# Weights laid out ahead, doubled maxima in other steps, and first maxima from the high parts alone

## What was changed

The weights and biases are laid out in DRAM in the form in which they are used (turned, k and q each doubled), so that the transposes and copies in the kernel go, and the biases come in one transfer. The order of the first loads changes with that. In the table of early maxima, the last maximum of chunk 1 is taken in step 5, and those of chunk 2 in steps 6 to 10; steps with two maxima are now 5, 7, 9, 10 and 13 (before 8, 9, 11, 14 and 16). The eight maxima of the first chunk use only the high parts of q and k (64 rows of contraction instead of 128), so they no longer wait for the low part of k, whose second half VectorE now makes after the first four maxima. The row of the first two tiles' maxima is turned into a work bank, and the projection q1 goes behind the two first score tiles.

```diff
@@ -32,7 +32,7 @@
 IDENTITY_MADE = 2
 SETUP_MADE = 14
 
-WARM_UP = (10, 4)
+WARM_UP = 10
 
 FIRST = ["k0", "q0", "k1", "q1"]
 
@@ -45,9 +45,9 @@
 
 
 EARLY = 18
-EARLY_MAXES = {0: (1, 1, 1), 1: (1, 2, 1), 2: (1, 3, 1), 3: (1, 4, 1), 4: (1, 5, 1), 5: (1, 6, 1), 6: (1, 7, 1),
-               7: (2, 0, 1), 8: (2, 1, 2), 9: (2, 3, 2), 10: (2, 5, 1), 11: (2, 6, 2),
-               12: (3, 0, 1), 13: (3, 1, 1), 14: (3, 2, 2), 15: (3, 4, 1), 16: (3, 5, 2), 17: (3, 7, 1)}
+EARLY_MAXES = {0: (1, 1, 1), 1: (1, 2, 1), 2: (1, 3, 1), 3: (1, 4, 1), 4: (1, 5, 1), 5: (1, 6, 2),
+               6: (2, 0, 1), 7: (2, 1, 2), 8: (2, 3, 1), 9: (2, 4, 2), 10: (2, 6, 2),
+               11: (3, 0, 1), 12: (3, 1, 1), 13: (3, 2, 2), 14: (3, 4, 1), 15: (3, 5, 1), 16: (3, 6, 1), 17: (3, 7, 1)}
 
 MAX_TURNS = {0: ("mt", 0, 1), 4: ("mt", 1, 0), 8: ("mt", 1, 1)}
 QK_STEPS, FIRST_QK_STEPS = (7, 11), (10, 13)
...
@@ -163,17 +163,15 @@
 
         identity = sbuf("identity", [128, 128], fp32)
         identity_r = sbuf("identity_r", [128, 128], fp32r)
-        w_qk = sbuf("w_qk", [2 * HEAD, CHANNELS], fp32)
-        w_v = sbuf("w_v", [CHANNELS, CHANNELS], fp32)
+        w_v_plain = sbuf("w_v_plain", [CHANNELS, CHANNELS], fp32)
         w_qk_t = sbuf("w_qk_t", [CHANNELS, 2 * HEAD], fp32)
         w_qk_hi = sbuf("w_qk_hi", [CHANNELS, 2 * HEAD], fp32r)
         w_qk_lo = sbuf("w_qk_lo", [CHANNELS, 2 * HEAD], fp32r)
         w_v_t = sbuf("w_v_t", [CHANNELS, CHANNELS], fp32)
-        w_kk_t = sbuf("w_kk_t", [CHANNELS, 2, HEAD], fp32)
-        w_qq_t = sbuf("w_qq_t", [CHANNELS, 2, HEAD], fp32)
-        b_qk = sbuf("b_qk", [2 * HEAD, 1], fp32)
-        b_kk = sbuf("b_kk", [2 * HEAD, 1], fp32)
-        b_qq = sbuf("b_qq", [2 * HEAD, 1], fp32)
+        w_kk_t = sbuf("w_kk_t", [CHANNELS, 2 * HEAD], fp32)
+        w_qq_t = sbuf("w_qq_t", [CHANNELS, 2 * HEAD], fp32)
+        all_biases = sbuf("all_biases", [2 * HEAD, 3], fp32)
+        b_kk, b_qq, b_qk = (all_biases[:, i:i + 1] for i in range(3))
         exp_of_identity = sbuf("exp_of_identity", [128, 1], fp32)
         b_v = sbuf("b_v", [128, CHANNELS], fp32)
         gamma_col = sbuf("gamma_col", [128, 1], fp32)
...
@@ -383,14 +380,10 @@
                 sp.dma_start(out[c // HALVES][:, quarter(c % HALVES)], y_sb[:, c % HALVES]).then_inc(y_stored[c % HALVES], 16)
 
             sp.dma_start(x_sb[:, 0, chunk(0)], x_dram[0][:, chunk(0)]).then_inc(first_x_loaded[0], 16)
-            for half in range(2):
-                sp.dma_start(b_kk[half * HEAD:(half + 1) * HEAD, :],
-                             bk.rearrange("(p a) -> p a", a=1)).then_inc(biases_loaded, 16)
-            for half in range(2):
-                sp.dma_start(b_qq[half * HEAD:(half + 1) * HEAD, :],
-                             bq.rearrange("(p a) -> p a", a=1)).then_inc(biases_loaded, 16)
+            sp.dma_start(all_biases[:, :], biases).then_inc(biases_loaded, 16)
             sp.dma_start(x_sb[:, 0, chunk(1)], x_dram[0][:, chunk(1)]).then_inc(first_x_loaded[1], 16)
-            sp.dma_start(w_v[:, :], Wv).then_inc(rest_loaded, 16)
+            sp.dma_start(w_v_plain[:, :], w_turned[3]).then_inc(rest_loaded, 16)
+            sp.dma_start(w_qk_t[:, :], w_turned[2]).then_inc(w_qk_loaded, 16)
             sp.dma_start(b_v[:, :], bv.rearrange("(a c) -> a c", a=1).broadcast_to([128, CHANNELS])).then_inc(rest_loaded, 16)
             sp.dma_start(gamma_col[:, :], gamma.rearrange("(p a) -> p a", a=1).broadcast_to([128, 1])).then_inc(rest_loaded, 16)
             load_x(1)
@@ -483,7 +476,7 @@
                 bias = gamma_bv[:, :].rearrange("p (a c) -> p a c", a=1).broadcast_to([TILE, CHUNK_TILES, CHANNELS])
                 pool.tensor_tensor(place, place, bias, ALU.add).then_inc(with_bias_done, 1)
 
-            pool.wait_ge(w_ready, 3)
+            pool.wait_ge(w_qk_loaded, 16)
             pool.tensor_scalar(w_qk_hi[:, :], w_qk_t[:, :], 0.0, 1.0, ALU.add, ALU.mult).then_inc(w_split, 1)
             pool.wait_ge(w_split, 1)
             pool.tensor_tensor(w_qk_lo[:, :], w_qk_t[:, :], w_qk_hi[:, :], ALU.subtract).then_inc(w_split, 1)
@@ -533,6 +526,7 @@
 
             def project_qk(n, h, place):
                 if n == 1:
+                    pe.wait_ge(w_qk_loaded, 16)
                     wait_x(pe, n)
                     last = pe.matmul(place, w_qk_t[:, :], image(n)[:, chunk(h)], start=True, stop=True)
                 else:
@@ -638,52 +632,49 @@
                     pe.transpose(place[:, 0:128], identity[:, :], identity[:, :])
 
             pe.wait_ge(pool_setup, IDENTITY_MADE)
-            keep_busy(WARM_UP[0], sums[:, 0])
-            pe.wait_ge(w_qk_loaded, 2 * 16)
-            pe.transpose(bank(0)[:, 0:128], w_qk[:, :], identity[:, :]).then_inc(w_turned, 1)
-            keep_busy(WARM_UP[1], sums[:, 0])
+            keep_busy(WARM_UP, sums[:, 0])
 
             def project_first(name):
                 h = int(name[1])
                 place = scores[:, h] if name[0] == "k" else bank(1 - h)
                 pe.wait_ge(first_x_loaded[h], 16)
-                pe.matmul(place, (w_kk_t if name[0] == "k" else w_qq_t)[:, :].rearrange("c a m -> c (a m)"),
+                pe.matmul(place, (w_kk_t if name[0] == "k" else w_qq_t)[:, :],
                           x_sb[:, 0, chunk(h)], start=True, stop=True).then_inc(first_done, 1)
 
             for name in FIRST[:3]:
-                pe.wait_ge(w_ready, 1 if name[0] == "k" else 3)
+                pe.wait_ge(w_kk_loaded if name[0] == "k" else w_qq_loaded, 16)
                 project_first(name)
             def first_max(n):
                 t, h = FIRST_ORDER[n]
                 if n >= CHUNK_TILES:
 
                     pe.wait_ge(neg_max_done, n - CHUNK_TILES + 1)
-                max_scores(0, t, h, sums[:, first_bank(t, h)])
+                pe.matmul(sums[:, first_bank(t, h)], q_hihi[0][0:HEAD, tile(t)], k_hilo[0][0:HEAD, chunk(h)],
+                          start=True, stop=True).then_inc(mx_done, 1)
 
             pe.wait_ge(first_hi_done, FIRST.index("q0") + 1)
-            pe.wait_ge(first_lo_done, 1)
             first_max(0)
             first_max(1)
-            pe.wait_ge(rest_loaded, 3 * 16)
-            pe.transpose(bank(0)[:, 0:128], w_v[:, :], identity[:, :]).then_inc(w_turned, 1)
-            pe.wait_ge(first_lo_done, HALVES)
+            pe.wait_ge(first_hi_done, FIRST.index("k1") + 1)
             first_max(2)
             first_max(3)
             pe.wait_ge(w_v_ready, 1)
+            pe.wait_ge(first_lo_done, 1)
             project_v(0, 0, scores[:, 0])
             first_max(4)
             first_max(5)
             first_max(6)
             pe.wait_ge(neg_max_r_done, 1)
             pe.wait_ge(pool_setup, SETUP_MADE)
-            turn_max(0, range(PAIR), scores[:, 1])
+            turn_max(0, range(PAIR), bank(0))
             first_max(7)
-            project_first(FIRST[3])
             pe.wait_ge(first_q_lo_done, 1)
             pe.wait_ge(first_ones_done, HALVES * 16)
             pe.wait_ge(first_v_done, 1)
-            for s in range(AHEAD):
-                score_tile(s)
+            score_tile(0)
+            pe.wait_ge(first_lo_done, HALVES)
+            score_tile(1)
+            project_first(FIRST[3])
 
             pe.wait_ge(neg_max_done, CHUNK_TILES + PAIR + 1)
             project_v(0, 1, sums[:, PAIR])
@@ -738,8 +729,8 @@
 
         @block.scalar
         def _(act):
-            act.dma_start(w_qk[0:HEAD, :], Wq).then_inc(w_qk_loaded, 16)
-            act.dma_start(w_qk[HEAD:2 * HEAD, :], Wk).then_inc(w_qk_loaded, 16)
+            act.dma_start(w_kk_t[:, :], w_turned[0]).then_inc(w_kk_loaded, 16)
+            act.dma_start(w_qq_t[:, :], w_turned[1]).then_inc(w_qq_loaded, 16)
 
             act.wait_ge(pool_setup, IDENTITY_MADE)
             act.activation(exp_of_identity[:, :], identity[:, 0:1], ACT.Exp)
...
@@ -793,26 +784,26 @@
                 wait(act, total_done, u - 1)
                 act.activation(low_sum[:, u % 2], sums[:, part_banks(u), 0:CHANNELS], ACT.Copy).then_inc(low_sum_done, 1)
 
-            act.wait_ge(biases_loaded, 4 * 16)
+            act.wait_ge(biases_loaded, 16)
             def first_k(h):
                 act.wait_ge(first_done, FIRST.index(f"k{h}") + 1)
-                act.activation(k_hilo[0][:, chunk(h)], scores[:, h], ACT.Identity, bias=b_kk[:, :]).then_inc(first_hi_done, 1)
+                act.activation(k_hilo[0][:, chunk(h)], scores[:, h], ACT.Identity, bias=b_kk).then_inc(first_hi_done, 1)
 
             def first_q(h, place):
                 act.wait_ge(first_done, FIRST.index(f"q{h}") + 1)
-                act.activation(q_hihi[0][:, chunk(h)], place, ACT.Identity, bias=b_qq[:, :]).then_inc(first_hi_done, 1)
+                act.activation(q_hihi[0][:, chunk(h)], place, ACT.Identity, bias=b_qq).then_inc(first_hi_done, 1)
 
             first_k(0)
             first_q(0, bank(1))
             first_k(1)
```

(56 more changed lines are left out.)

## What the kernel has to compute

```python
B, C, CI, H, W = (8, 128, 64, 32, 32)
xf = x.reshape(b, c, n)                                  # n = 1024
q = jnp.einsum('oc,bcn->bon', Wq, xf) + bq[None, :, None]
k = jnp.einsum('oc,bcn->bon', Wk, xf) + bk[None, :, None]
v = jnp.einsum('oc,bcn->bon', Wv, xf) + bv[None, :, None]
attn = jnp.einsum('bci,bcj->bij', q, k)
attn = jax.nn.softmax(attn, axis=-1)
out = jnp.einsum('bcn,bmn->bcm', v, attn).reshape(b, c, h, w)
return gamma * out + x
```

## Baseline

| what | us |
|---|---|
| time, median of 3 runs (233.38 to 233.8) | 233.54 |
| the profiled execution's own time | 232.45 |
| its span | 230.7 |
| TensorE matmul (PE) busy | 220.9 (96%) |
| GpSimd (POOL) busy | 189.8 (82%) |
| ScalarE (ACT) busy | 177.6 (77%) |
| VectorE (DVE) busy | 167.6 (73%) |
| chain that ended last, TensorE's share | 88% |

### Profiler output for the unedited kernel

The page is one execution under the profiler, slowest core; times in us unless marked ns, Lnnn a source line. Parts: engine busy times, 40 slices in busy tenths (PEclk is TensorE's granted clock), DMA queues, the critical chain, the costliest instruction groups (busy, mean ns, idle before and its releaser), DMA issues.

```text
span 230.7 us, 5342 instructions
## 1 busy us (share of the span) xinstructions
PE 220.9 (96%) x1864; PEld 204.6 (89%) x1864; DVE 167.6 (73%) x344; ACT 177.6 (77%) x342; POOL 189.8 (82%) x163
## 2 busy tenths in 40 slices
PE   7899988889999999999999999999999999999994
PEld 5477877779999999999999999999999999999994
DVE  1675878677888778867987778778787777776444
ACT  2588966667888788977887788878888878878980
POOL 8769899377998979988798969989799877798871
PEclk9999999999999999999999999999999999999999
DMA  3751930295305870096503961076301951101011
GB/s 94 207 234 42 205 119 4 44 232 146 130 3 134 185 220 11 2 229 155 171 0 90 225 174 63 2 175 149 139 0 33 230 147 51 47 0 18 31 50 45
DMA packets 17882, 24.43 MB, mean 106 GB/s; under 512 B 9920, under 2 KB 10688, under 8 KB 17856
## 3 DMA queue, kind: packets, MB, share of 16 engines
q1 hardware_dynamic: 17552, 23.96, 40.2%
q10 hardware_dynamic: 304, 0.13, 0.2%
HBM read 8.59 MB, written 4.19 MB: 55 GB/s over the span
## 4 chain that ended last, share of the span: by engine, by line
PE 88%; DVE 5%; DMA 2%; ACT 2%; SPq 1%; issue 1%; ACTq 0%
PE sums L618 25%; PE scores L598 13%; PE sums L632 12%; PE work L554 12%; PE scores L599 12%; PE work L548 5%; DVE neg_max L849 2%; DMA q_lomax<-neg_max_r 1%; DMA w_qk<-in_L_conv_Wk 1%; PE work L542 1%; PE work L543 1%; PE work L541 1%; PE sums L554 1%; PE scores L650 1%; PE sums L537 1%; SPq L378 1%
## 5 line engine op out<-in xcount | busy, mean ns | idle before, releaser
L476 POOL TENSOR_TENSOR weight_lo<-weight,weight_hi 128x512 bf16<-128x512 f32 x97 | 135.2, 1409 | 23.5 <-ACT weight_hi L788 22.7
L785 ACT ACTIVATE weight<-scores 128x512 f32<-128x512 f32 x128 | 76.8, 600 | 12.6 <-PE scores L599 5.2
L849 DVE TENSOR_REDUCE neg_max<-work 128x1 f32<-128x512 f32 x120 | 81.7, 683 | 5.5 <-PE work L554 5.5
L618 PEld LDWEIGHTS sums<-values,weight_hi 128*128 128x128 f32 x504 | 76.8, 189 | 4.9
L618 PE MATMUL sums<-values,weight_hi 128*128 128x258 f32 x504 | 80.7, 282 | 0.0
L788 ACT ACTIVATE weight_hi<-scores 128x512 fp32r<-128x512 f32 x128 | 76.8, 600 | 0.0
L598 PE MATMUL scores<-q_hihi,k_hilo 128*128 128x256 f32 x256 | 71.1, 300 | 1.0 <-DMA q_lomax<-neg_max_r 1.0
L599 PE MATMUL scores<-q_lomax,k_hione 128*128 128x256 f32 x256 | 66.2, 281 | 0.0
L554 PE MATMUL work<-k_hilo,q_hihi 128*128 128x512 f32 x120 | 49.1, 412 | 2.8 <-DVE values L845 1.4
L598 PEld LDWEIGHTS scores<-q_hihi,k_hilo 128*128 128x128 f32 x256 | 48.3, 189 | 2.9 <-DMA q_lomax<-neg_max_r 1.4
L599 PEld LDWEIGHTS scores<-q_lomax,k_hione 128*128 128x128 f32 x256 | 48.4, 189 | 1.0 <-issue 0.5
(11 more groups left out here) (84 smaller groups left out, 153.0 us busy)
## 6 DMA issues: line engine op xcount, KB each, us to landing
x_turned_sb<-in_x_turned SPq DMA_DIRECT2D x8, 512.0 KB, 5.3
out<-y_sb SPq DMA_DIRECT2D x15, 256.0 KB, 2.7
x_sb<-in_x SPq DMA_DIRECT2D x7, 512.0 KB, 4.8
q_hihi<-qk_hi SPq DMA_DIRECT2D x12, 256.0 KB, 4.5
q_lomax<-qk_lo SPq DMA_DIRECT2D x7, 256.0 KB, 5.7
k_hione<-qk_hi SPq DMA_DIRECT2D x7, 256.0 KB, 5.3
k_hilo<-qk_hi SPq DMA_DIRECT2D x6, 256.0 KB, 3.2
k_hilo<-qk_lo SPq DMA_DIRECT2D x6, 256.0 KB, 5.7
```

The costliest lines, as they stand in the source:

```text
L476: pool.tensor_tensor(weight_lo[:, r], weight[:, r], weight_hi[:, r], ALU.subtract).then_inc(weight_lo_pool_done, 1)
L618: last = pe.matmul(sums[:, u % 2 * PAIR + it, 0:VCOLS], weight_hi[:, r, part_tile(kt, it)], values[p][:, key_tile(s, kt)], start=(j == 0 a ...
L785: act.activation(weight[:, r], scores[:, s % 2], ACT.Exp)
L849: dve.reduce_max(neg_max[:, t, h:h + 1], place, AX.X, negate=True).then_inc(neg_max_done, 1)
```

## Timing with the edit

Change in run time: -0.92%.

The changed kernel takes 230.9 us (median of 7 runs, 230.33 to 231.92) against 233.38 us of the kernel before in the runs beside it: 2.48 us less. The ratio of the runs is 0.9908 with an interval of 0.9884 to 0.9932, which on 233.38 us is 2.1 us, between 1.6 and 2.7. The forecast was 4.6 us less. The two profiled executions lie only 0.53 us apart (231.92 and 232.45 us), so the traces tell of mechanisms here, and the gain is told by the runs.

A forecast was written before the change was run, and what follows sets the result against it. The prediction took TensorE, busy 220.9 of 230.7 us, to bound the kernel. It summed 233.54 - 1.8 (head) - 2.8 (steps 7 to 16) = 228.9 us, range 227.7 to 231.2.

The forecast's parts named there:

- the head: Kernel start: earlier first projection and a subtraction moved off the path, together 1.96 us, counted as 1.8 us.
- the first image's steps: Steps 7 to 16: the new table of maxima removes four TensorE waits, sum 3.24 us, counted as 2.8 us.
- four removed waits: Steps 7 to 16: TensorE waits of 0.71, 0.86, 0.95 and 0.72 us; three at second maxima, one at chunk 2's row.
- the 0.77 us subtraction: Head: k's low part, between the first and third maximum, moves behind the first four maxima, saving 0.77 us.
- the earlier start of the projections: Head: with laid-out weights the first projection starts near 3.9 us instead of 5.0, saving up to 1.19 us.
- The strongest way to the other side: Doubled steps 9 and 10: VectorE wait before the qk projection, head DMAs late; near 234.5 us, chance of slower 0.03.
- Two of the forecast's readings: TensorE waits only in the head and first image's sixteen steps; GpSimd busy without a break from about 25 to 37.6 us.

## Review

### Why the prediction was half right

The forecast was 228.9 us, as 1.8 us from the head and 2.8 us from the first image's steps. Measured were 230.9 us against 233.38: 2.48 of 4.6 us by the medians, 2.1 by the ratio of the runs. The direction and the places were right; both terms were too large, the second by far. The new table of maxima alone brought 0.94 us and the new head alone 1.2 us, which add up to the 2.1 us. The main cause of the shortfall is that the table's four removed waits did not turn into gains: its maxima made new waits, on VectorE above all.

**The table of maxima, the main miss.** The forecast summed four waits of TensorE (0.71, 0.86, 0.95 and 0.72 us) and took off 0.44 us for the other engines. With the new table as the only change the kernel took 232.19 us against 233.13 (ratio 0.9956, 0.9935 to 0.9977): 0.94 us. The failed step is that the waits could be added up as gains: all four are gone from the trace, as forecast, but the maxima that were drawn ahead made new waits. The largest part of the shortfall that a run shows is VectorE's queue in steps 5 to 7. The new table doubles step 5, and behind its two maxima stand, in VectorE's fixed order, a rounding, the low weights of step 6 (1.39 us there, of which 0.85 passed until GpSimd had ended an instruction), an inverse, a sum and the next maxima; TensorE can't have a bank until they are through. Between the scores of steps 8 and 10 the kernel went from 3.27 to 4.67 us, of which one more maximum explains 0.23. With that one subtraction of low weights moved to GpSimd, the stretch took 3.85 us, and from step 4 to 22 the kernel was 0.57 us faster. That run left the banks of the v projection as they were, so they alone do not explain the 4.67 us.

**The next limit.** Steps 13 to 20 did win 3.37 us (0.46 of it by two maxima moved earlier), more than the three waits that the forecast had placed there (2.53 us). TensorE then reached the first maximum of chunk 4 before k's low part for image 2 had landed, and steps 20 to 22 took 3.84 us instead of 3.26. With that maximum one step later the wait was gone and 0.24 us saved; the rest turned into a wait for a bank. With this edit and the move of the low weights together, the time from step 4 to 22 fell from 34.86 to 34.03 us. So 0.83 us of the 1.74 that this stretch stayed behind the forecast (1.06 instead of 2.8) is shown. The rest stays open: the trace has VectorE's queue again behind the doubled step 9, and in steps 10 to 13, where the removed wait was 0.71 us, only 0.14 was won; no run took this apart.

**The head, mis-sized.** It was forecast that the first projection starts near 3.9 us, and that the 0.77 us subtraction leaves the path; both are so (3.88 us, and it is not in the chain). With the new head as the only change the kernel took 231.93 us against 233.13 (ratio 0.9958, 0.9938 to 0.9977): 1.2 us and not 1.8. What the sum missed is TensorE's rate, and the term that it mis-sized is the earlier start of the projections. In the trace that the forecast read, the granted clock's upper level begins at 4.88 us and the first projection at 5.00, so every pair of matmuls ran at 1.02 to 1.10 us; the forecast moved them forward at that price. Moved forward, the first pair took 2.08 us and the second 1.91 in the changed kernel's trace, where the upper level begins at 7.86 us. With 30 filler transposes ahead instead of 10, all three pairs took 1.02 us, and from the first projection to the first scores it took 7.25 us instead of 9.32. A start that is earlier by a microsecond at the lower level so gives back only about half of it. The five traces of the new head with the short filler agree: the upper level begins at 6.12, 6.51, 6.71, 7.28 and 7.86 us, and the first scores at 12.30, 12.47, 12.57, 12.85 and 13.20. At full rate the head would have brought some 1.7 us, near the forecast. This is an estimate: 1.12 us from the earlier start (3.88 instead of 5.00) and 0.59 from the shorter way to the scores of step 4 (13.92 us in the trace with 30 transposes, 14.51 before).

**The strongest way to the other side.** As the likeliest way to a slower kernel, the forecast named a wait on VectorE ahead of the qk projection behind the doubled steps 9 and 10, which GpSimd's full queue would hand on to the sums over the low weights. The wait is there: 0.13 us in the changed kernel, and 0.35 once the low weights of step 6 were moved. TensorE waits for GpSimd nowhere after the start in either trace, and the kernel stayed faster. Two of the forecast's readings were off without bearing on the outcome: TensorE also waits 3.1 us after the first image, at the kernel's end, and GpSimd's work, called unbroken to 37.6 us, has a gap of 0.24 us and runs on to 38.1.

### What to carry to other kernels

The length of a wait in the trace is not yet what its removal brings: here four waits of 3.24 us brought 1.06. Follow the engine that has to do the moved work, in its own order, and look for the next transfer that the faster stage will reach. Before work is doubled in a step, list what that engine has queued behind it; here moving one subtraction of 1.39 us off that queue gave back 0.57 us, more than half of what the table had brought. And work at the very start of a kernel must not be priced by rows from an execution in which TensorE's clock had already risen.

### What the runs showed of the hardware

- The same pair of 128x512 float32 matmuls took 2.08 us at first and 1.02 us later, a factor of two, which fits the two levels of TensorE's clock (1.2 and 2.4 GHz). The mean granted clock of the profile reads 1.00 in both stretches, because the trace has no record of the clock ahead of the first one at the upper level. Where that first record begins differs by execution, though TensorE had been busy with transposes since 1.5 us in every one: at 4.88 us in the kernel before, whose first pair took 1.02 us from 5.00 on, at 6.12 us with the new head alone, whose third pair took 1.02 us from 6.76 on, and at 7.86 us in the changed kernel, whose third pair, from 7.46 on, still took 1.23. The Trainium skill's page "TensorE: Matmul & The Clock Gate" (Part 1: The HAM clock gate) has the clock halved until activity releases it, at a point that varies because the free-running window in which activity is watched "doesn't reset when your kernel starts"; the traces agree that the rate is halved at first and that the point varies, by the times just given. That the spread of the changed kernel's runs (230.33 to 231.92 us) comes from this is likely, but not shown, since most of those runs have no trace.
- VectorE's subtraction of low weights, one form and one line, took from 0.68 to 1.62 us in the changed kernel. The one on the chain took 1.39 us; it began while GpSimd was subtracting for x's low part, and ended 0.54 us after GpSimd had ended that:

```profile
26.72 1.29 POOL L450 TENSOR_TENSOR x_lo<-x_sb,x_hi 128x512 fp32r<-128x512 f32 x1
...
27.16 1.39 DVE L878 TENSOR_TENSOR weight_lo<-weight,weight_hi 128x512 bf16<-128x512 f32 x1
...
50.48 0.69 DVE L878 TENSOR_TENSOR weight_lo<-weight,weight_hi 128x512 bf16<-128x512 f32 x1
```

  The Trainium skill's page "SBUF — State Buffer" (Who interferes with whom) has a VectorE instruction with two SBUF inputs contend with a GpSimd instruction that reads SBUF; this trace agrees with it. Of the 31 subtractions in it, 18 began while a GpSimd instruction had more than 0.3 us left to run, and each of them ended 0.53 to 0.56 us after that instruction; the other 13 began with no more than 0.03 us of one left, and took 0.68 or 0.69 us.
